# Other heads' query rows: computed once, plain, and moved into the stack by small transfers

## The diff under test

q 1 is now the plain product of the 128 channels of heads 4 to 19 by the query rows, once, and stands directly behind q 0 in the orders of TensorE, ScalarE and VectorE. ScalarE copies it to float32 (kept for the image scores) and to a float16 high part, VectorE makes the low part, and SyncE moves the parts to the stack with twelve transfers of 32 rows, ahead of those of the keys. GpSimd clears the query stack first and no longer spreads the weights. In step 8 only the channels of the first four heads are computed again, and the image keys are laid out in two blocks to match. On VectorE, v 2 and rows 2 change places. The maxima and scores of steps 1 and 2 get new places, and the turn of step 2's maxima moves from step 0 to step 1.

```diff
-        PE_ORDER = stages_of("""norms, k0 0, k1 0, k0 1, q 0, k0 2, m 0 0, m 0 1, k0 3, k1 1, m 0 2, m 0 3, v 0, turn 0, s 0, s 1, k1 2,
-            v 1, k1 3, v 2, s 2, v 3, s 3, v 4, q 1""")
-        ACT_ORDER = stages_of("""k0 0, k1 0, k0 1, q 0, k0 2, k0 3, rows 0, rows 1, k1 1, v 0, s 0, k1 2, s 1, v 1, k1 3, rows 2, v 2, s 2,
-            v 3, s 3, v 4, q 1, read 0""")
-        DVE_ORDER = stages_of("""norms, k0 0, k1 0, weights, k0 1, q 0, k0 2, m 0 0, m 0 1, k0 3, m 0 2, m 0 3, parts 0, k1 1, turned 0, v 0,
-            rows 1, k1 2, lo 0 0, v 1, k1 3, rows 2, v 2, lo 0 2, v 3, v 4, lo 0 3, m 1 0, q 1, m 1 1, m 1 2, m 1 3, parts 1, turned 1""")
-        POOL_ORDER = stages_of("""power, const 1, rest, const 2, unit, identity, scale 0, rows 0, const 3, const 4, lo 1, first 0, first 1,
+        PE_ORDER = stages_of("""norms, k0 0, k1 0, k0 1, q 0, q 1, k0 2, m 0 0, m 0 1, k0 3, k1 1, m 0 2, m 0 3, v 0, turn 0, s 0, s 1, k1 2,
+            v 1, k1 3, v 2, s 2, v 3, s 3, v 4""")
+        ACT_ORDER = stages_of("""k0 0, k1 0, k0 1, q 0, q 1, k0 2, k0 3, rows 0, rows 1, k1 1, v 0, s 0, k1 2, s 1, v 1, k1 3, rows 2, v 2, s 2,
+            v 3, s 3, v 4, read 0""")
+        DVE_ORDER = stages_of("""norms, k0 0, k1 0, weights, k0 1, q 0, q 1, k0 2, m 0 0, m 0 1, k0 3, m 0 2, m 0 3, parts 0, k1 1, turned 0, v 0,
+            rows 1, k1 2, lo 0 0, v 1, k1 3, v 2, rows 2, lo 0 2, v 3, v 4, lo 0 3, m 1 0, m 1 1, m 1 2, m 1 3, parts 1, turned 1""")
+        POOL_ORDER = stages_of("""power, const 1, const 2, unit, identity, scale 0, rows 0, const 3, const 4, lo 1, first 0, first 1,
             values 1""")
...
-                maximum(1, (0, 2, 4, 6), 10)
-                score(1, (12, 15, 18, 21), (18, 0, None, None))
-                maximum(2, (12, 15, 18, 21), 25)
+                maximum(1, (0, 3, 5, 7), 13)
+                score(1, (14, 17, 20, 23), (20, 0, None, None))
+                maximum(2, (14, 17, 20, 23), None)
+            elif m == 1:
+                work.extend([(6, 0, "turn", 2), (6, 1, "rows", 2), (3, 0, "lo", 1, 3)])
+                score(2, (7, 11, 15, 19), (14, 0, 25, None))
+                maximum(3, (7, 11, 15, 19), 25)
             elif m + 1 < PAIRS:
                 score(m + 1, (1, 6, 11, 16), (7, 0, 20, 24))
-                if m == 1:
-                    work.append((2, 0, "lo", 1, 3))
+                if m == 2:
+                    work.append((2, 0, "lo", 2, 3))
...
-            def stack_rows(quad, r, part):
+            def stack_rows(stack, quad, r, part):
 
                 own = slice((quad - 1) * QUAD * DH, quad * QUAD * DH)
-                sp.dma_start(k_stack[r:P:KINDS, quad, 0:TK], part[own, :]).then_inc(quad_in[quad], 16)
+                sp.dma_start(stack[r:P:KINDS, quad, 0:part.shape[1]], part[own, :]).then_inc(quad_in[quad], 16)
+
+            sp.wait_ge(pro_act, ACT_AT["q", 1])
+            sp.wait_ge(pro_dve, DVE_AT["q", 1])
+            sp.wait_ge(q_zero, 1)
+            for quad in range(1, QUADS):
+                for r, part in ((0, q_part[0]), (1, q_part[0]), (2, q_part[1])):
+                    stack_rows(q_stack, quad, r, part)
...
-            def rest():
-                pool.wait_ge(query_landed, 16)
-                pool.wait_ge(wq_done, 1)
-                for g in range(MG):
-                    last = stack_weights(nc.gpsimd, wq_stack[:, g, :], wq_plain[:, g, :], Q_QUADS[1])
-                last.then_inc(wq_done, 1)
...
-                quads = Q_QUADS[i]
-                return nc.scalar.activation(q_stack[:, quads, :].rearrange("p g s -> p (g s)"),
-                                            BANKS["q", i][:, 0:(quads.stop - quads.start) * S], ACT.Identity,
-                                            scale=col_sb[:, Q_SIGN])
+                if i == 0:
+                    return nc.scalar.activation(q_stack[:, 0, :], BANKS["q", 0][:, 0:S], ACT.Identity,
+                                                scale=col_sb[:, Q_SIGN])
+                nc.scalar.activation(qT_sb[:, 0, :], BANKS["q", 1], ACT.Copy)
+                return nc.scalar.activation(q_part[0][:], BANKS["q", 1], ACT.Copy, scale=Q_SCALE)
...
-                quads = Q_QUADS[i]
-                for n in range(quads.stop - quads.start):
-                    for g in range(MG):
-                        weights = wq_stack[:, g, (quads.start + n) * P:(quads.start + n + 1) * P]
-                        last = nc.tensor.matmul(BANKS["q", i][:, n * S:(n + 1) * S], weights, xT_sb[:, g, :],
-                                                start=(g == 0), stop=(g == MG - 1))
+                weights = wq_stack if i == 0 else wq_plain[:, :, FAR]
+                for g in range(MG):
+                    last = nc.tensor.matmul(BANKS["q", i][:, 0:S], weights[:, g, :], xT_sb[:, g, :],
+                                            start=(g == 0), stop=(g == MG - 1))
                 return last
...
+                near = NEAR.stop
+                for g in range(MG):
+                    nc.tensor.matmul(max_ps[0:near, 0, 0:S], wq_plain[:, g, NEAR], xT_sb[:, g, :],
+                                     start=(g == 0), stop=(g == MG - 1))
+                for n, own, cols in ((P, FAR, slice(0, FAR_IP)), (near, NEAR, slice(FAR_IP, HEADS * IP))):
+                    for e in range(NE):
+                        nc.tensor.matmul(max_ps[0:n, 1, cols], wkip_sb[:, e, own], ip_rep[:, e, cols],
+                                         start=(e == 0), stop=(e == NE - 1))
                 for mg in range(MG):
-                    for g in range(MG):
-                        nc.tensor.matmul(max_ps[0:CG, 0, mg * S:(mg + 1) * S], wq_plain[:, g, mg * CG:(mg + 1) * CG],
-                                         xT_sb[:, g, :], start=(g == 0), stop=(g == MG - 1))
...
                 elif c == 0:
-                    pe.wait_ge(pro_dve, DVE_AT["q", 1])
-                    pe.wait_ge(quad_in[quad], 16 * 3)
+                    pe.wait_ge(quad_in[quad], 16 * 6)
```

More of the change, by code:

```diff
@@ L103, in xattn @@
         values_sb, wv_ip, ident32 = bundle("values_sb", values_in, (NE, C + IP), (1, P))
-        image_sb, wkip_sb, wvip_sb, x_sb, smask_sb = bundle("image_sb", image_in, (NE, C), (NE, C), (1, C), (1, 1))
+        image_sb, wkip_sb, wvip_sb, x_sb, smask_sb, own_keys_sb = bundle(
+            "image_sb", image_in, (NE, C), (NE, C), (1, C), (1, 1), (1, HEADS * IP))
         output_sb, wout_sb, own_head_sb = bundle("output_sb", output_in, (MG, C), (MG, HEADS * IP))
@@ L109, in xattn @@
         wk_stack = sb("wk_stack", [P, NE, P], F32)
-        wq_stack = sb("wq_stack", [CG, MG, QUADS * P], F32)
+        wq_stack = sb("wq_stack", [CG, MG, P], F32)
         ones_sb = sb("ones_sb", [P, P], F32)
@@ L119, in xattn @@
         v_parts = sb("v_parts", [P, 2, NT, C + IP], F16)
-        qT_sb = sb("qT_sb", [CG, MG, S], F32)
+        qT_sb = sb("qT_sb", [P, 2, S], F32)
+        q_part = [sb(f"q_{part}", [P, S], F16) for part in ("hi", "lo")]
         ip_sq = sb("ip_sq", [P, NE, IP], F32)
@@ L124, in xattn @@
         ip_rn = sb("ip_rn", [P, IP], F32)
-        ip_keysT = sb("ip_keysT", [CG, MG, HG * IP], F32)
+        ip_keysT = sb("ip_keysT", [P, HEADS * IP], F32)
         ip_valuesT = sb("ip_valuesT", [CG, MG, HEADS * IP], F32)
@@ L173, in xattn @@
         wk_done, wq_done = sem("wk_done"), sem("wq_done")
+        q_zero = sem("q_zero")
         const_rows = sem("const_rows")
@@ L217, in xattn @@
             for order in (PE_ORDER, ACT_ORDER, DVE_ORDER, POOL_ORDER))
-        BANKS = {("norms",): val_ps[1][:, 512 - IP:512], ("q", 0): sc_ps[0][:, 0, :], ("q", 1): val_ps[1]}
+        BANKS = {("norms",): val_ps[1][:, 512 - IP:512], ("q", 0): sc_ps[0][:, 0, :], ("q", 1): val_ps[1][:, 0:P]}
         BANKS.update({("k0", c): sc_ps[1][:, c % 2, :] for c in range(NCH)})
@@ L224, in xattn @@
                       ("v", 4): max_ps[:, 1, :]})
-        BANK_BEFORE = {("k0", 2): ("k0", 0), ("k0", 3): ("k0", 1), ("v", 0): ("k1", 0), ("k1", 1): ("norms",),
-                       ("v", 2): ("v", 0), ("k1", 2): ("k1", 1), ("v", 4): ("v", 1), ("k1", 3): ("k1", 2), ("q", 1): ("k1", 3)}
-        VALUES_AFTER = [("v", 2), ("q", 1)]
+        BANK_BEFORE = {("k0", 2): ("k0", 0), ("k0", 3): ("k0", 1), ("v", 0): ("k1", 0), ("q", 1): ("norms",), ("k1", 1): ("q", 1),
+                       ("v", 2): ("v", 0), ("k1", 2): ("k1", 1), ("v", 4): ("v", 1), ("k1", 3): ("k1", 2)}
+        VALUES_AFTER = [("v", 2), ("k1", NCH - 1)]
         def max_banks(m, c):
@@ L253, in row_pieces @@
             return [(P, s)] if s.stop < NT else [(P, slice(s.start, NT - 1)), (STACK, slice(NT - 1, NT))]
-        Q_QUADS = [slice(0, 1), slice(1, QUADS)]
+        FIRST_QUAD = slice(0, 1)
+        NEAR, FAR = slice(0, QUAD * DH), slice(QUAD * DH, C)
+        FAR_IP = (FAR.stop - FAR.start) // DH * IP
         K_SIGN, K_LO, K_CONST, Q_SIGN, Q_LO, V_TAIL = (slice(i, i + 1) for i in range(6))
@@ L338, in maximum @@
                     work.append((place, 1, "max", n, first + c))
```

(75 more changed lines are left out.)

## The program it belongs to

```python
B, S, C = hidden_states.shape          # 4, 256, 160
H = HEADS                              # 20
Dh = C // H                            # 8
text_ehs = encoder_hidden_states[:, :-NUM_TOKENS]
ip_ehs = encoder_hidden_states[:, -NUM_TOKENS:]
q = heads(hidden_states @ W_q)
k_t = heads(text_ehs @ W_k)
v_t = heads(text_ehs @ W_v)
scores_t = jnp.einsum('bhsd,bhtd->bhst', q, k_t) * attn_scale
probs_t = jax.nn.softmax(scores_t, axis=-1)
text_out = jnp.einsum('bhst,bhtd->bhsd', probs_t, v_t)
k_ip = heads(ip_ehs @ W_k_ip)
v_ip = heads(ip_ehs @ W_v_ip)
attn_scores = jnp.einsum('bhsd,bhnd->bhsn', q, k_ip) * attn_scale
qsem = _l2norm(jnp.einsum('bhst,bte->bhse', probs_t, text_ehs))
sem = jnp.einsum('bhse,bne->bhsn', qsem, _l2norm(ip_ehs))
probs_ip = jax.nn.softmax(attn_scores + SEM_SCALE * sem, axis=-1)
probs_ip = probs_ip * spatial_mask[None, None, :, None]
ip_out = jnp.einsum('bhsn,bhnd->bhsd', probs_ip, v_ip)
out = (text_out + IP_SCALE * ip_out) @ W_out + b_out + residual
```

## Where the time went without the edit

| what | value |
|---|---|
| time, median of 3 runs | 153.17 us (153.16 to 173.88) |
| the profiled execution's own time | 152.27 us |
| its span, slowest core (all: 148.4 to 150.5) | 150.5 us |
| TensorE busy | 143.9 us, 96% |
| VectorE busy | 93.3 us, 62% |
| ScalarE busy | 88.2 us, 59% |
| GpSimd busy | 53.7 us, 36% |
| mean granted TensorE clock of that core | 1.000 |

### One profiled run, no edit

How to read it: one execution, slowest core, us unless ns; L and a number is a source line. 1 busy time by engine, 2 the same in 40 slices (tenths; PEclk the granted TensorE clock), 3 DMA queues, 4 the chain that set the end, 5 groups by cost and what they waited for, 6 DMA issues and landing times.

```text
span 150.5 us, 3210 instructions; the slowest of 8 cores (148.4 to 150.5 us)
## 1 busy us (share of the span) xinstructions
PE 143.9 (96%) x1299; PEld 109.1 (73%) x1299; DVE 93.3 (62%) x176; ACT 88.2 (59%) x177; POOL 53.7 (36%) x63
## 2 busy tenths in 40 slices
PE   7999979999897999999999999999999999999992
PEld 7894467885665777777777787777777788788761
DVE  0114896688776877665874785776677635243752
ACT  3024659961296983875857948939848664820230
POOL 4526992551019461061141430610610610618110
PEclk9999999999999999999999999999999999999999
DMA  4899500166400000000000000000000000000000
GB/s 83 221 256 287 189 24 5 28 171 178 119 0 2 4 2 0 4 0 0 4 0 0 0 4 0 0 4 0 0 4 0 2 4 0 0 4 0 0 2 22
DMA packets 4845, 6.12 MB, mean 41 GB/s; under 512 B 835, under 2 KB 4238, under 8 KB 4830
## 3 DMA queue, kind: packets, MB, share of 16 engines
q1 hardware_dynamic: 4302, 5.47, 13.4%
q10 hardware_dynamic: 528, 0.44, 1.0%
HBM read 4.55 MB, written 0.08 MB: 31 GB/s over the span
## 4 chain that ended last, share of the span: by engine, by line
PE 85%; DVE 11%; ACT 1%; issue 1%; DVEq 0%
PE val_ps L991 21%; PE val_ps L992 19%; PE val_ps L994 17%; DVE mx L703 6%; PE sc_ps L961 4%; PE max_ps L940 4%; PE val_ps L859 3%; PE sc_ps L859 3%; PE max_ps L879 3%; PE max_ps L1041 3%; PE val_ps L847 1%; PE val_ps L879 1%; DVE p_lo L296 1%; DVE k_stack L647 1%; PE max_ps L904 1%
## 5 line engine op out<-in xcount | busy, mean ns | idle before, releaser
L991 PE MATMUL val_ps<-aug,p_hi 128*128 128x269 f16 (+1 forms) x260 | 71.9, 280 | 0.0
L992 PE MATMUL val_ps<-aug,p_hi 128*128 128x269 f16 (+1 forms) x260 | 71.5, 278 | 0.0
L994 PE MATMUL val_ps<-aug,p_lo 128*128 128x269 f16 x240 | 66.7, 278 | 0.0
L703 DVE TENSOR_REDUCE mx<-max_ps 128x2 f32<-128x800 f32 (+1 forms) x36 | 35.7, 991 | 22.5 <-PE max_ps L940 22.5
L558 ACT ACTIVATE p<-sc_ps 128x1024 f32<-128x1024 f32 (+1 forms) x40 | 34.9, 872 | 11.7 <-PE sc_ps L961 11.7
L560 ACT ACTIVATE p_hi<-sc_ps 128x1024 f16<-128x1024 f32 (+1 forms) x40 | 34.8, 871 | 0.0
L302 POOL COPY aug<-v_parts 128x208 f16<-128x208 f16 (+2 forms) x21 | 9.5, 453 | 67.3 <-PE val_ps L992 67.3
L991 PEld LDWEIGHTS val_ps<-aug,p_hi 128*128 128x128 f16 (+1 forms) x260 | 25.3, 97 | 8.4 <-issue 0.7
L992 PEld LDWEIGHTS val_ps<-aug,p_hi 128*128 128x128 f16 (+1 forms) x260 | 25.5, 98 | 3.7
L296 POOL TENSOR_TENSOR p_lo<-p,p_hi 128x1024 f16<-128x1024 f32 x11 | 24.4, 2223 | 6.9 <-ACT p_hi L560 6.9
L994 PEld LDWEIGHTS val_ps<-aug,p_lo 128*128 128x128 f16 x240 | 23.4, 98 | 4.2
(11 more groups left out here) (131 smaller groups left out, 134.5 us busy)
## 6 DMA issues: line engine op xcount, KB each, us to landing
c_rows<-in_ctx SPq DMA_DIRECT2D x3, 512.0 KB, 10.4
cT_raw<-in_ctxT SPq DMA_DIRECT2D x2, 416.0 KB, 7.8
k_stack<-k_hi SPq DMA_DIRECT2D x8, 103.8 KB, 2.4
cT_raw<-in_ctxT SPq DMA_DIRECT2D x2, 208.0 KB, 4.6
k_stack<-k_lo SPq DMA_DIRECT2D x4, 103.8 KB, 2.4
image_sb<-in_image SPq DMA_DIRECT2D x1, 400.5 KB, 3.6
cT_raw<-in_ctxT SPq DMA_DIRECT2D x1, 349.0 KB, 8.6
values_sb<-in_values SPq DMA_DIRECT2D x1, 228.0 KB, 9.5
```

The source lines that it names most:

```text
L703: nc.vector.tensor_reduce(mx[:, :, c], max_banks(m, c)[:, :, 0:n], AX.X, ALU.max).then_inc(max_free, 1)
L991: nc.tensor.matmul(acc, hi, x_hi, start=(s == 0), stop=False)
L992: last = nc.tensor.matmul(acc, hi, x_lo, start=False, stop=(s == NT - 1))
L994: nc.tensor.matmul(acc, p_lo[:, par, a, s, :], x_hi, start=False, stop=False)
```

## Expected

The prediction took TensorE, busy 96% of the span, to bound the kernel. Its terms, 1.5 + 0.43 - 0.15 - 0.1, summed to 1.7 us less: 151.5 us, range 149.8 to 152.9.

## Measured

New time over old: 1.021, so slower.

The kernel got slower, by about 2%: 155.84 us median of 4 executions (155.39 to 156.97), where the kernel before takes 153.16 us beside it. The ratio, estimated from the single executions, is 1.021, with a 95% interval of 1.016 to 1.027 (the two medians alone give 1.018). A second measurement on another occasion gave 1.016 (1.002 to 1.030). Left out of every ratio are the executions in which a whole die runs at a lower clock, such as the one of 173.88 us, and one of 154.63 us in the first experiment, which lies over 1.5% above the fastest of its kernel and would make that ratio 1.005.

A forecast was written before the change was run, and what follows sets the result against it.

The forecast's parts named there:

- the gain of 1.5 us from two waits of TensorE for turned row maxima: Steps 1 and 2: turns placed 3 and about 7 slots later should remove both waits, 1.5 us less.
- 0.1 us for a new wait: Step 1 carries its scores later, which may open a smaller wait, counted as 0.1 us lost.
- The first maxima chunk of step 1: Must wait for VectorE's v_parts of v 4; expected at about 34.1 us against 33.98 before, net 0.1 to 0.2 us lost.
- the 1.3 us saved on TensorE: TensorE around v 4: the saving was expected to turn into a wait there, net 0.1 to 0.2 us lost.
- The delay of 0.5 us for the plain product: In front of k0 2: the four-record product, about 0.45 to 0.7 us, starts everything behind it about 0.5 us later.
- The products for the image tokens: At the end: the query product for the images halves from 8 records, 0.87 us of the chain, 0.43 us less.
- The twelve transfers to the query stack: On SyncE: they fly while it has nothing else to send, long before step 2 needs them.
- The strongest way to a slower kernel: Step 1, with scores up to place 19, starves step 2 by 2 us, together with a late q_stack: 153.5 us.

The follow-up runs named there:

- the first experiment: The kernel after with VectorE's subtraction for the first unit of step 1 at place 18 of step 0, not 20: 1.003 times the kernel before (0.999 to 1.008).
- the query part alone: The kernel after with the old places of steps 0 and 1 put back: 1.007 times the kernel before (1.003 to 1.011).

## Afterwards

### Why the prediction was wrong

It forecast 151.5 us, a gain of 1.7 us, and 152.9 us at most; the kernel takes 155.8 us, 2.7 us more than the kernel before beside it.

**The main cause.** VectorE and GpSimd each subtract a part of the probabilities for step 1, and while the one that starts first does, the other is kept out. Before the change VectorE came first by 0.02 us on every core; the new places of steps 0 to 2 made it come second by 0.07 us. Its subtraction then took 3.14 in place of 1.22 us, TensorE waited 2.1 us for it at the start of step 1, and on some cores its clock fell to half behind the wait, which costs 1.4 to 1.7 us more. With that one subtraction set two places earlier, the kernel after took 1.003 times the kernel before, in place of 1.021; and the kernel before, with VectorE delayed by a reduction of 0.16 us, took 1.019 times its own time.

The Trainium skill, on the page "SBUF — State Buffer", section "SBUF: two separate sides", calls the SBUF port pair that VectorE and GpSimd share "an exclusive lock, not a bandwidth split", which a VectorE operation with two SBUF inputs also takes against a GpSimd operation that reads SBUF. This case agrees: both subtractions have two inputs there. When VectorE starts first, its own takes 1.22 us, as when it is alone; when it starts second, it is longer by about the time of one of GpSimd's (3.14 against 1.22 us, one of GpSimd's taking 2.1).

**The step that failed: the gain of 1.5 us from two waits of TensorE for turned row maxima, which later places should remove, against 0.1 us for a new wait.** The two waits went, but the step priced the delays in places of TensorE's order and took VectorE's durations as fixed. It never looked at what the other engines did at that moment. VectorE's subtraction stood at place 20 of step 0 in place of 18, as the diff says, and the trace of the kernel before had both starts, 42.58 and 42.60 us on core 5. The stretch between steps 0 and 1, 1.38 us before, became 2.38 us. And the term was too large even without the collision: with the subtraction set back to place 18, two other waits, of 0.6 and 0.3 us, stood in place of the two of 1.5 us. From the first turn to the end that kernel takes 128.9 us, 0.4 less than the kernel before, and its time is 1.003 times (0.999 to 1.008) that of the kernel before, so that of the forecast gain of 1.7 us nothing is seen.

**The price of a wait.** The prediction counted a wait at its length. On core 5, which kept its clock behind the 2.1 us wait, this is right; on core 3 the wait cost 1.7 us beside its length, and the slowest core sets the time. The Trainium skill's page "TensorE: Matmul & The Clock Gate", Part 1, says that the default state is throttled and that activity releases it, at 1.2 and 2.4 GHz. The windows agree with the two levels: 0.50 in the 2 us windows of cores 2 and 4 behind their waits, and 1.00 before them.

**The first maxima chunk of step 1: right, but for the clock.** The prediction said that the 1.3 us saved on TensorE would turn into a wait for v 4's values, and that the chunk would start 0.1 to 0.2 us later. There is a new wait of 1.2 us. On core 5 the chunk starts at 32.19 us in place of 31.88, 0.3 us later, of which 0.2 us is the later arrival of data at the start; 0.1 us is left. The delay of 0.5 us for the plain product was 0.45 us. What the prediction did not count is that this wait, too, can be followed by half clock.

**The products for the image tokens: wrong in sign.** The prediction counted 0.43 us less, because the query product has half as many records. That product did shrink (0.88 to 0.56 us), but its four records for 32 channels are dearer each than the eight for 80 were, and the rest grew: with blocks of 64 and 16 columns in place of two of 40 the key and value products went from 1.15 to 1.55 us, the score products from 0.37 to 0.49, and the last product, which is the same as before, from 0.58 to 0.70. All of it went from 2.98 to 3.30 us, 0.3 us more.

**The twelve transfers to the query stack: right.** The prediction said that they would cost nothing. With all of them in the kernel but the old places, VectorE's subtraction took 1.23 us, and no wait of TensorE named a transfer to the query stack. That kernel still took 1.007 times the kernel before (1.003 to 1.011), 1.1 us. Its clean cores take 129.1 us behind the first turn, 0.2 less than before, and the plain product costs 0.45 us in front of it: some 0.2 us in all. The larger part is the clock behind the new 1.2 us wait: the slowest core of its profiled execution lost 1.6 us to it, and four of its seven executions lie at 154.0 to 154.1 us, the other three at 152.5 to 152.9, which makes 0.8 us in the mean. That the clock fell at the same place in the other executions is not shown, as only their mean clocks are known.

**The strongest way to a slower kernel** that the prediction named was that the late scores of step 1 leave step 2 waiting, at 153.5 us. TensorE waited at the start of step 1, and for VectorE's subtraction.

The start of the slowest core adds to the profiled span and proves nothing: core 3 reached its first turn at 23.20 us, core 5 at 19.68, the latest core before at 21.17 us. Core 3's first float32 products took 1.7 us for four records where core 5's took 0.95. Cores 1 and 3 of the kernel before show the same pace (3.36 and 3.12 us for eight), so it is not special to the change; why core 3 reached its first turn 2.0 us behind the latest core before stays open.

### What to carry to other kernels

When a diff moves work on VectorE or GpSimd by a few tenths of a microsecond, look in the trace of before for the operations with two SBUF inputs that start close together on the two engines, and ask who comes first; a lead of 0.02 us is no lead. Set the subtraction that TensorE waits for earlier, which brought the ratio from 1.021 to 1.003 here, or let GpSimd wait for it, which gave 1.0 us on a clean core but no gain in the time that is clear of noise. And price a new wait, in a kernel whose TensorE is otherwise full, above its length, by what the clock may lose behind it on one core of eight: here waits of 1.2, 2.1 and 3.0 us each had a core with half clock behind them, at 1.4 to 2.5 us each, and the wait of 1.0 us before had none on eight cores.

### What the runs showed of the hardware

- The recorded duration of an operation holds the time in which it is kept out: VectorE's subtraction was recorded as 3.14 us and GpSimd as busy all the while, and no row names a wait. Two undisturbed ones on GpSimd took 4.21 us together; with one of VectorE beside them it was 5.19 or 5.27 us, whoever came first.
- The same wait does not cost every core the same: of the eight cores with a wait of 3.0 us, four lost half the clock behind it and four lost nothing. A wait of 1.2 us was followed by it on core 2 of the kernel after (0.50 at 34 to 36 us) and on core 0 of the kernel with the query part alone, which lost 1.6 us by it.
